# Combining the experts' rows of a graph layer beside the last expert steps, with the residual kept in SBUF

### Which function is being tuned?

```python
x = x + gnn(layernorm(x), ...)        # x: 6250 x 256 f32, 106250 edges, relu(sum of messages + loop + bias)
n = layernorm(x)                      # (n is the experts' input, and what moe is added to)
v, i = top_k(n @ gate_w + gate_b, 2)  # 16 experts
w = softmax(v)
expert_out[e] = relu(n @ w1[e] + b1[e]) @ w2[e] + b2[e]     # 256 -> 512 -> 256
moe = w[0] * expert_out[i[0]] + w[1] * expert_out[i[1]]
y = n + moe
out = x + (y - mean(y)) / sqrt(var(y) + 1e-5) * gamma + beta
```

### Which lines change?

The expert rows are stored over the pages they came from (`disp_d`), so `y_d` goes; the residual stays in SBUF (`res`, over the tile's `xnT_all`), so `pair_d` goes, and n is recovered from the residual by its mean and root. SyncE counts stored steps in order, and a tile's gather waits for the count that this tile needs. In the tail ScalarE copies the pages out of PSUM, b2 comes in as a one-row matmul, and only one row of b2 is loaded there. VectorE mixes four tiles at a time and works out the reciprocal roots by a guess and three Newton steps.

```diff
@@ steps and their count
+STORED_BEHIND = 2
+SEEN_STORED = MIXED_STEPS - RING - STORED_BEHIND
+            def note_stored(n):
+                sp.wait_ge(yo_stored[n % RING], 16 * (n // RING + 1))
+                sp.nop(nofuse=True).then_inc(steps_stored, 1)
@@ SyncE, tail
                 if s < STEPS:
-                    sp.dma_start(w2_s[s % RING], w2_cat[bass.ds(expert_of(s), P), :]).then_inc(w2_loaded[s % RING], 16)
-                sp.dma_start(y_d[bass.ds(row_of(s - RING), P), :], yo[s % RING][:, :]).then_inc(yo_stored[s % RING], 16)
+                    sp.dma_start(w2_s[s % RING][:, 0:4 * D], w2_cat[bass.ds(expert_of(s), P), 0:4 * D]
+                                 ).then_inc(w2_loaded[s % RING], 16)
+                    sp.dma_start(w2_s[s % RING][0:1, 4 * D:5 * D], w2_cat[bass.ds(expert_of(s), 1), 4 * D:5 * D]
+                                 ).then_inc(w2_loaded[s % RING], 16)
+                sp.dma_start(disp_d[bass.ds(row_of(s - RING), P), :], yo[s % RING][:, :]).then_inc(yo_stored[s % RING], 16)
...
+                note_stored(s - RING - STORED_BEHIND)
...
-            for t in range(E_BUFS):
-                load_pair(t)
-            for t in range(TILES):
-                i = t % E_BUFS
-                sp.wait_ge(o_ready, t + 1)
-                for at, n in x_rows(t):
-                    sp.dma_start(out[t * P + at:t * P + at + n, :], o_e[i][at:at + n, :]).then_inc(o_stored[i], 16)
+            for a in range(0, TILES - 1, E_TILES):
+                n = min(E_TILES, TILES - 1 - a)
+                sp.wait_ge(o_ready, a + n)
+                sp.dma_start(out[a * P:(a + n) * P, :].rearrange("(t p) d -> p t d", p=P),
+                             xnT_all[:, a:a + n, :, :].rearrange("p t k n -> p t (k n)")).then_inc(o_stored, 16)
@@ GpSimd
             def gather_y(t):
                 i = t % E_BUFS
                 if t >= E_BUFS:
-                    pool.wait_ge(mixed, t - E_BUFS + 1)
+                    pool.wait_ge(o_ready, t - E_BUFS + 1)
+                stored = pool.value_load(stored_t[0:1, TILES - 1 - t:TILES - t], min_val=1, max_val=STEPS - SEEN_STORED)
+                pool.wait_ge(steps_stored, stored)
...
-            for i in range(RING):
-                pool.wait_ge(yo_stored[i], 16 * len(range(i, STEPS, RING)))
@@ ScalarE
+            def keep_y(s):
+                act.wait_ge(mm2_done, s + 1)
+                act.wait_ge(yo_stored[s % RING], 16 * (s // RING))
+                s_.copy(yo[s % RING][:, :], y_p[:, 0:D]).then_inc(yo_ready, 1)
-                    store_pair(t - 1)
@@ VectorE, main loop
             def norm2(t):
-                v.tensor_scalar(pr[:, 1, :], pr[:, 0, :], mv_c[:, 0:1], rs_c[:, :], ALU.subtract, ALU.mult
+                v.tensor_scalar(xn2[t % PAIRS][:, :], res[t], mv_c[:, 0:1], rs_c[:, :], ALU.subtract, ALU.mult
                                 ).then_inc(xn2_ready, 1)
-                dve.drain()
-                v.tensor_tensor(pr[:, 0, :], pr[:, 0, :], bet[:, :], ALU.add).then_inc(pair_ready, 1)
@@ VectorE, tail
-            for s in range(MIXED_STEPS, STEPS + 2):
-                add_b2(s - 2)
             def mix(tiles):
...
+                    v.scalar_tensor_tensor(y_e[i][0], y_e[i][0], wt[:, 0, t:t + 1], res[t], ALU.mult, ALU.add)
...
+                    v.scalar_tensor_tensor(y_e[i][0], y_e[i][1], wt[:, 1, t:t + 1], y_e[i][0], ALU.mult, ALU.add)
+                    v.tensor_tensor(res[t], res[t], bet[:, :], ALU.add)
...
+            def root_of(tiles):
...
+                v.tensor_scalar(y.bitcast(I32), i, -1.0, float(GUESS), ALU.mult, ALU.add)
+                for _ in range(3):
+                    v.tensor_tensor(u, y, y, ALU.mult)
+                    v.tensor_tensor(u, u, h, ALU.mult)
+                    v.scalar_tensor_tensor(y, u, -1.5, y, ALU.add, ALU.mult)
...
+            for a in range(0, TILES, E_TILES):
+                tiles = range(a, min(a + E_TILES, TILES))
+                mix(tiles)
+                emit(tiles)
@@ TensorE
             def down(s):
...
+                behind = s >= MIXED_STEPS - 2
+                if behind:
+                    mm(y_p[:, 0:D], ones[0:1, :], w2_s[s % RING][0:1, 4 * D:5 * D], start=True, stop=False)
```

More of the change, by code:

```diff
@@ L75 @@
 BANK = 512
-E_BUFS = 8
+E_BUFS = 12
+E_TILES = 4
+GUESS = 0x5F3759DF - (1 << 22) - (1 << 31)
 def certain(t):
@@ L104, with w2_count @@
 MIXED_STEPS = 2 * (TILES + 2 - MIX_FROM)
+STORED_BEHIND = 2
+SEEN_STORED = MIXED_STEPS - RING - STORED_BEHIND
+def w2_count(s):
+    return 16 * (s // RING + 1) + 16 * len([n for n in range(s % RING, s + 1, RING) if n >= MIXED_STEPS])
 def build(nc, x, src, dst, etype, eweight, basis, comp, loop_w, h_bias, gate_w, gate_b, w1_cat, w2_cat,
@@ L120, in build @@
         xn_d = dram("xn_d", (TILES * P, D))
-        pair_d = dram("pair_d", (TILES * P, 2 * D))
         disp_d = dram("disp_d", (PAGES * P, D))
-        y_d = dram("y_d", (PAGES * P, D))
         ident = sb("ident", [P, P])
@@ L206, in build @@
         x_c = [sb(f"x_c{i}", [P, D]) for i in range(2)]
-        pair = [sb(f"pair{i}", [P, 2, D]) for i in range(PAIRS)]
+        xn2 = [sb(f"xn2_{i}", [P, D]) for i in range(PAIRS)]
         st_c = sb("st_c", [P, 6])
         mv_c = sb("mv_c", [P, 2])
-        sd_c = sb("sd_c", [P, 1])
+        sd_all = sb("sd_all", [P, TILES])
         rs_c = sb("rs_c", [P, 1])
@@ L263, in build @@
         wden = sb("wden", [P, TILES])
[L264 to L267, removed]
+        eps_half = sb("eps_half", [P, TILES])
+        st_e = sb("st_e", [P, E_TILES, 6])
+        mv_e = sb("mv_e", [P, E_TILES, 2])
+        var_half = sb("var_half", [P, E_TILES])
+        guess_i = sb("guess_i", [P, E_TILES], I32)
+        root = sb("root", [P, E_TILES])
+        root_a = sb("root_a", [P, E_TILES])
+        ends_q = sb("ends_q", [1, EXPERTS, TILES])
+        stored_t = sb("stored_t", [1, TILES], I32)
         rows = [rows_all[:, k, :] for k in range(HEAD)]
@@ L281, in build @@
                  for i in range(2)]
[L282 to L286, removed]
+        res = [xnT_all[:, t, :, :].rearrange("p k n -> p (k n)") for t in range(TILES)]
+        y_e = [[rows_all[:, 2 * i + k, :] for k in range(2)] for i in range(ROUNDS)]
+        y_e += [[hot_flat[:, (2 * i + k) * D:(2 * i + k + 1) * D] for k in range(2)] for i in range(E_BUFS - ROUNDS)]
+        keep_q = dw_all[0:1, 0, 0:EXPERTS * TILES].rearrange("p (e t) -> p e t", t=TILES)
+        last_q = dw_all[0:1, 1, 0:EXPERTS * TILES].rearrange("p (e t) -> p e t", t=TILES)
         bank = [ctx.enter_context(nc.psum_tensor(f"bank{i}", [P, BANK], F32)) for i in range(8)]
@@ L347, in build @@
         x2T_ready = sem("x2T_ready")
-        pair_ready = sem("pair_ready")
-        pair_stored = sem("pair_stored")
         logits_done = sem("logits_done")
@@ L372, in build @@
         exp_done = sem("exp_done")
-        pr_loaded = [sem(f"pr_loaded{i}") for i in range(E_BUFS)]
+        ends_known = sem("ends_known")
+        steps_stored = sem("steps_stored")
         y_loaded = [sem(f"y_loaded{i}") for i in range(E_BUFS)]
-        mixed = sem("mixed")
-        std3_ready = sem("std3_ready")
         o_ready = sem("o_ready")
-        o_stored = [sem(f"o_stored{i}") for i in range(E_BUFS)]
+        o_stored = sem("o_stored")
         block = ctx.enter_context(nc.Block())
@@ L497, in _ @@
                          zeros[:, :].unsqueeze(1).to_broadcast([P, CLEAR_FIRST, D])).then_inc(zero_rows, 16)
-            sp.dma_start(y_d[TRASH:TRASH + 2 * P, :].rearrange("(k p) d -> p k d", p=P),
+            sp.dma_start(disp_d[TRASH:TRASH + 2 * P, :].rearrange("(k p) d -> p k d", p=P),
                          zeros[:, :].unsqueeze(1).to_broadcast([P, 2, D])).then_inc(trash_zeroed, 16)
@@ L505, in _ @@
                     clear(t)
-            def load_pair(t):
-                i = t % E_BUFS
-                sp.dma_start(pr_e[i], pair_d[t * P:(t + 1) * P, :]).then_inc(pr_loaded[i], 16)
+            def note_stored(n):
+                sp.wait_ge(yo_stored[n % RING], 16 * (n // RING + 1))
+                sp.nop(nofuse=True).then_inc(steps_stored, 1)
             words = {}
@@ L525, in _ @@
             sp.wait_ge(moe_ready, len(BUILDS))
+            for n in range(SEEN_STORED - RING + 1, SEEN_STORED):
+                sp.wait_ge(yo_stored[n % RING], 16 * (n // RING + 1))
             for s in range(MIXED_STEPS, STEPS + RING):
@@ L542, in _ @@
                                  ).then_inc(w1_loaded[(s + 2) % RING], 16)
-            sp.wait_ge(agg_done, TILES)
-            sp.wait_ge(pair_stored, 16 * TILES)
-            for t in range(E_BUFS):
-                load_pair(t)
-            for t in range(TILES):
-                i = t % E_BUFS
-                sp.wait_ge(o_ready, t + 1)
-                for at, n in x_rows(t):
-                    sp.dma_start(out[t * P + at:t * P + at + n, :], o_e[i][at:at + n, :]).then_inc(o_stored[i], 16)
[L553 to L557, removed]
+                note_stored(s - RING - STORED_BEHIND)
```

(131 more changed lines are left out.)

### What does the profiler show before the change?

One profiled execution on the slowest core, in us unless ns is written; L12 is line 12 of the kernel. 1 busy time (PEld: TensorE's weight loads), 2 busy tenths in 40 slices (PEclk: granted clock), 3 DMA queues, 4 the chain that ended last, 5 costly groups with the idle time before them and its releaser, 6 DMA issues.

```text
span 1628.6 us, 32676 instructions
## 1 busy us (share of the span) xinstructions
PE 1289.7 (79%) x8412; PEld 1159.9 (71%) x8412; DVE 858.7 (53%) x3792; ACT 307.0 (19%) x907; POOL 1046.8 (64%) x1082
## 2 busy tenths in 40 slices
PE   3777787787789999898998899999898989994000
PEld 1346676676788898898898888888888879994000
DVE  5633655555645565555565565556555531112888
ACT  3320000000012121121121122111121133441000
POOL 3447777777777777777777777777777600003775
PEclk9898787887889999999999999999999999997555
DMA  4564444444577778777777777787776769996776
GB/s 133 180 205 132 127 135 124 127 143 130 160 227 256 251 252 257 248 245 236 268 251 260 236 243 257 251 251 254 252 248 226 240 216 389 390 380 249 251 247 194
DMA packets 192309, 371.50 MB, mean 228 GB/s; under 512 B 43842, under 2 KB 117496, under 8 KB 192120
## 3 DMA queue, kind: packets, MB, share of 16 engines
q0 software_dynamic: 49728, 135.86, 27.9%
q10 hardware_dynamic: 59748, 129.81, 23.3%
q1 hardware_dynamic: 82644, 103.66, 18.6%
HBM read 300.38 MB, written 68.40 MB: 226 GB/s over the span
## 4 chain that ended last, share of the span: by engine, by line
POOL 33%; PE 32%; issue 18%; DVE 7%; DVEq 4%; DMA 2%; POOLq 1%; SPq 1%; ACT 1%; ACTq 0%; PEld 0%; PEldq 0%
POOL rows_all L596 25%; PE bank L1482 8%; PE bank L1493 8%; PE bank L1394 5%; PE bank L1438 4%; POOL disp_d L614 3%; POOL xnT_all L636 3%; PE bank L1335 3%; PE bank L1300 2%; POOL rows_r L604 2%; DVEq L383 1%; PE bank L1435 1%; DVE xnT_all L1275 1%; POOLq L383 1%; DMA rows_r<-xn_d,idx_r 1%
## 5 line engine op out<-in xcount | busy, mean ns | idle before, releaser
L596 POOL DMA_INDIRECT rows_all<-xn_d,idx_h x784 | 756.9, 965 | 254.7 <-issue 236.2
L1394 PE MATMUL bank<-hot_all,rows_all 128*128 128x128 f32 x3136 | 404.0, 283 | 30.0 <-DMA rows_all<-xn_d,idx_h 25.7
L1394 PEld LDWEIGHTS bank<-hot_all,rows_all 128*128 128x128 f32 x3136 | 377.4, 195 | 43.2 <-DMA rows_all<-xn_d,idx_h 23.0
L1482 PE MATMUL bank<-xdT,w_all 128*128 128x128 f32 x1808 | 228.0, 281 | 0.0
L1041 DVE SCALAR_TENSOR_TENSOR hot_all<-iota_n,dw_h 128x128 f32<-128x128 f32 x784 | 218.4, 346 | 5.7 <-issue 0.5
L1482 PEld LDWEIGHTS bank<-xdT,w_all 128*128 128x128 f32 x1808 | 219.1, 198 | 0.1
L636 POOL DMA_INDIRECT xnT_all<-y_d,slot_all x98 | 98.0, 1000 | 187.8 <-DMA y_d<-yo 158.3
L1493 PE MATMUL bank<-w_all,hT_all 128*128 128x256 f32 x904 | 214.1, 380 | 0.7 <-DVE yo L1199 0.6
L1438 PE MATMUL bank<-bas,zts 128*128 128x256 f32 x784 | 192.2, 402 | 0.0
L1438 PEld LDWEIGHTS bank<-bas,zts 128*128 128x128 f32 x784 | 162.0, 207 | 25.8
L1493 PEld LDWEIGHTS bank<-w_all,hT_all 128*128 128x128 f32 x904 | 163.6, 191 | 18.4 <-issue 1.2
(11 more groups left out here) (215 smaller groups left out, 1339.8 us busy)
## 6 DMA issues: line engine op xcount, KB each, us to landing
w_all<-w_in ACTq DMA_DIRECT2D x74, 640.0 KB, 5.8
w_all<-w_in ACTq DMA_DIRECT2D x76, 514.0 KB
w_all<-w_in SPq DMA_DIRECT2D x39, 640.0 KB, 5.9
w_all<-w_in SPq DMA_DIRECT2D x37, 514.0 KB
rows_all<-xn_d,idx_h POOLq DMA_INDIRECT x784, 3.5
pair_d<-pair ACTq DMA_DIRECT2D x49, 256.0 KB, 2.5
xnT_all<-pair_d SPq DMA_DIRECT2D x49, 256.0 KB, 4.0
disp_d<-zeros SPq DMA_DIRECT2D x46, 256.0 KB
```

The source lines that it names most:

```text
L596: g.indirect_dma_start(out=rows[k], out_offset=None, in_=xn_d, in_offset=bass.IndirectOffsetOnAxis(ap=idx_h[t % IDX_RING][:, k:k + 1], axi ...
L1394: last = mm(windowed(h, at), rows_[:, h * P:(h + 1) * P], hot_.rearrange("p (b n) -> p b n", b=BASES), start=start, stop=stop, skip_group_ ...
L1482: last = mm(h_p[s % 2][:, f * P:(f + 1) * P], w1_s[s % RING][:, k * FF + f * P:k * FF + (f + 1) * P], xdT[s % RING][:, k, :], start=(k == ...
```

### How long did it take before?

| what | value |
|---|---|
| time, median of 3 runs | 1630.41 us (1630.32 to 1632.28) |
| the profiled execution's own time, and its span | 1630.43 us, 1628.6 us |
| TensorE matmul busy | 1289.7 us (79%) |
| GpSimd busy | 1046.8 us (64%) |
| VectorE busy | 858.7 us (53%) |
| DMA | 371.50 MB, mean 228 GB/s |

### Did it help?

The edit cost 3.6% of the run time.

| what | before | after |
|---|---|---|
| time, median | 1631.28 us (4 runs) | 1690.28 us (1688.65 to 1690.67, 4 runs) |
| ratio to before, 95% interval | | 1.036 (1.0342 to 1.0378) |
| profiled span | 1628.6 us | 1688.8 us |
| TensorE busy | 1289.7 us | 1327.4 us |
| VectorE busy | 858.7 us | 856.5 us |

The kernel became 59 us slower. The slices of the page after (42.2 us each) show the same picture as before: a stretch with TensorE alone, and then one with GpSimd and VectorE alone.

A forecast was written before the change was run, and what follows sets the result against it. Longest of three chains from 1340 us: TensorE near 1500 us, VectorE near 1507 us, DMA at its limit adding 5 to 8 us; output stores of 17 to 20 us follow, giving 1528 us span, 1530 us time, range 1508 to 1558 us.

The forecast's parts named there:

- the overlap: Tail: the last 143 us of gathering and mixing, until then alone, would be laid beside the expert steps.
- The step's length: TensorE in the tail: the one-row b2 matmul adds about 0.43 us a step, 17 us over 39 steps, ending near 1500 us.
- 3.4 us a tile: VectorE's mixing, with beta addition and root operations: 49 tiles take 167 us, ending near 1507 us.
- contention: DMA beside the tail's steps: weight loads at 307 GB/s plus gathers at 80 GB/s reach its limit, adding 5 to 8 us.
- way to slower: Tail: gathers hold back weight loads and SyncE issues loads late; 6.8 us a step, about 1635 us; slower given 0.02.
- The output: Kernel's end: 6.4 MB of output leave after about 1507 us, taking some 17 to 20 us at 380 GB/s.
- The main loop: The part ahead of the tail, up to about 1335 us: it should stay as it is.

### Why was the prediction wrong?

The prediction was 1530 us; the time was 1690.28 us. The step that failed is the overlap: gathering and mixing the experts' rows took the last 143 us alone, and "the change lays those 143 us beside the steps" of the tail, the expert steps behind the main loop. Next to none of it was laid there.

**The main cause.** Two costs were added and almost nothing was hidden. A one-row matmul lengthened every step of the tail (28.6 us less with it alone left out), and nine small VectorE operations for each group of four tiles, the Newton steps, lengthened the combine (32.6 us less with them alone left out). These were to be paid out of an overlap of 143 us, but that overlap gave 12.0 us: with all gathers waiting for all 113 steps the kernel took 1702.29 us instead of 1690.28 us. The two costs less the overlap are 49 of the 59 us. With both costs and the beta addition left out it took 1625.66 us, 0.29% under the kernel before.

**Why there was no overlap.** It had been taken that a tile's pages fill over some eight tiles, as with even routing, and the prediction had no term for the count at which each tile's wait opens. By the reference on these inputs, three of the 16 experts get no rows and seven more get 11 to 84, fewer than the 128 of a page, so their pages run only at the end of the queue; a tile's count is the largest over all experts, and so every tile's count is 108 of 113. The trace showed the first gather at 1510.86 us, behind 178.0 us of waiting for SyncE's count. With a gate bias of zero, which leaves 561 to 1062 rows to each expert, the first gather started at 1340.02 us and the changed kernel took 1544.13 us, while the kernel before took 1633.47 us, one run each. Counting only the experts that a tile really sends rows to was not tried. The seven rare experts that get rows have 325 over 49 tiles, 6.6 a tile, and by the same counting tile 0 would then need 102 steps instead of 108, and 48 of the 49 tiles 101 or more: six steps of 4.55 us, an estimated 27 us earlier, and far from 143 us.

**The step's length.** The prediction gave the one-row matmul, which adds b2 in each step of the tail, 0.43 us, the price of a full one, and 17 us in all for 39 steps. That it lengthens each step was right and the size was off: a step went from 3.74 us to 4.55 us, 0.81 us, and the matmul runs in 41 steps, 33 us in all. With it alone left out an undisturbed step took 3.73 us again, but the kernel became only 28.6 us faster; TensorE's weight loads then waited for late pages, 5.9 us in all, against 1.0 us before the change. From its start to that of the next matmul are 0.63 us, and the rest is that the groups of matmuls on both sides of it each take 0.1 us longer from start to start: behind it the next weight load started together with its matmul instead of 0.1 us ahead. One row saved nothing against 128: the one-row matmul instructions took 426 ns each, the full ones 392 ns. The Trainium skill says of the weight load ("TensorE: Matmul & The Clock Gate", "LDWEIGHTS (loading the stationary operand)") that its time goes by columns and not by rows; here a load took 182 ns with one row and 189 ns with 128, so the trace agrees.

**VectorE.** The prediction gave VectorE 3.4 us a tile (its terms as printed, 2.3, 0.4 and 0.6 us, add up to 3.3 us); the trace has 13.0 to 13.5 us for four, 3.3 us a tile. The small operations, put at 0.2 us, take 0.24 us from one to the next. That was right, but it was meant to be hidden. Standing alone behind the steps it takes the place of 2.6 us a tile, the pace of GpSimd's gathers and of VectorE in the kernel before, and this is most of the 37.7 us by which the combine grew (from the first gather to the end 177.94 us instead of 140.26 us). The Newton steps are some 30 us of it: without them the kernel took 32.6 us less, 3 us of that ahead of the first gather. The Trainium skill says ("VectorE: DVE Perf Modes", "The TRN2 errata — SBUF-src ops pay a fixed extra latency per instruction") that each such instruction pays a fixed latency, so small ones are dear; here an operation took 0.16 us for one column and 0.16 us for four, so the trace agrees.

**DMA.** The prediction added 5 to 8 us for contention, and its way to slower was DMA at its limit. With even routing the gathers ran beside the steps at 386 GB/s and a DMA share of 1.03, and the step stayed at 4.55 us. It cost TensorE nothing at this step length; at the 4.17 us a step that the prediction had, no run shows it. Part of the way to slower was that SyncE, which now waits for older stores, would issue loads late: without the one-row matmul TensorE's weight loads did wait for late pages, 5.9 us in all, in the changed kernel as it stands never. The kernel ended on the slower side, but by another way.

**The output.** The prediction had the stores set the end, 17 to 20 us behind VectorE's last tile. After the change and with even routing the last store is issued right behind VectorE's last operation and the span ends 3 to 4 us later: the last tiles' combine sets the end.

**The main loop.** It was said to stay. The last scatter before the tail starts at 1331.88 us instead of 1329.08 us, and in the five other runs of the changed kernel, each with one or more edits, between 1328.85 us and 1330.63 us; so it stayed, within 3 us.

### What carries over to other kernels?

An overlap that opens on a count of finished work is worth what the data's own order lets through: before pricing it, work out for the real inputs which count each piece needs, above all where a maximum runs over experts, some of which may get nothing. Price the costs that such a change adds as if nothing were hidden, since those remain when it does not open. A small matmul or a small vector operation is to be priced by the distance between two starts in the timeline, with what it does to its neighbours, and not by its own duration.

### What did the runs show of the hardware?

A matmul of one row between two streams of full ones lengthened the step by 0.81 us, where a full one takes 0.43 us from start to start. The next weight load no longer started ahead of its matmul; the trace shows the weight loader idle for 0.33 us there, and why it waits is not settled. The DMA engines were at 390 GB/s and a share of 1.03 beside the steps before; beside the longer steps after, without the b2 rows, they were at 290 GB/s, and with even routing they carried the gathers as well, at 386 GB/s and a share of 1.03 again, and TensorE's step stayed the same, 4.55 us. A share above 1 did not mean there that TensorE waited.
